# One expert instead of a pair in the spare place of a mixture-of-experts layer

### What does this kernel compute?

```python
E, TOPK = (32, 2)
D, HID, BOT, OUT = (192, 512, 64, 192)
scores = softmax(xt @ gate_w.T)
topk_w, topk_idx = top_k(scores, TOPK)
h = gelu(einsum('nd,edh->enh', xt, W1) + b1)
h = gelu(einsum('enh,ehg->eng', h, W2) + b2)
z = einsum('eng,egb->enb', h, W3) + b3
out_all = einsum('enb,ebo->eno', z, Wl) + bl
y = sum over the two chosen experts of topk_w * out_all
```

### What was edited?

The spare place works on one expert instead of a pair. Its 64 token rows meet 512 inner units, of which one half of the columns of the array takes the first 256 and the other half the last 256; so every product has half the length or there are half as many of them. Of the weights only those of this expert are loaded, in six transfers whose addresses depend on the pair and on the side (first or second expert). The list of extra blocks is kept by expert (32 entries) and holds four numbers for each block: pair, side and two offsets into the biases. The place moves from index 11 to index 12; place 11 is begun in the loop over turns that comes before the unrolled steps, place 12 in these. The core of the diff:

```diff
-XAT = 11
+XAT = 12
...
+            def load_lo_alone(pair, side, s):
+                def piece(part, row, col):
+                    return experts_d[bass.ds(pair, 1), bass.ds(row, 64), bass.ds(col, HID)]\
+                        .rearrange("u p c -> p (u c)")
+                sp.dma_start(ring[0:64, s, FRONT:FRONT + HID], piece(0, side * 0, side * -HID + 2 * HID)).then_inc(s_xlo, 16)
+                sp.dma_start(ring[64:P, s, FRONT:FRONT + HID], piece(1, side * 64, side * HID)).then_inc(s_xlo, 16)
+                sp.dma_start(ring[64:P, s, 2 * HID:MID], piece(1, side * 0 + 64, side * 2 * HID)).then_inc(s_lo[s], 16)
+            def load_mid_alone(pair, side, s):
+                sp.dma_start(ring[:, s, MID:MID + HT * HID],
+                             experts_d[bass.ds(pair, 1), :, bass.ds(side * (HT * HID) + MID, HT * HID)]
+                             .rearrange("u p c -> p (u c)")).then_inc(s_mid[s], 16)
+            def load_hi_alone(pair, side, s):
+                sp.dma_start(ring[:, s, HI:HI + HT * BOT],
+                             experts_d[bass.ds(pair, 1), :, bass.ds(side * (HT * BOT) + HI, HT * BOT)]
+                             .rearrange("u p c -> p (u c)")).then_inc(s_hi[s], 16)
+                sp.dma_start(ring[64:P, s, WC - D:WC],
+                             experts_d[bass.ds(pair, 1), bass.ds(side * 64, 64), WC - D:WC]
+                             .rearrange("u p c -> p (u c)")).then_inc(s_xwl, 16)
...
+            first_pair = sp.value_load(x_pair[:, 0:1], min_val=0, max_val=UNITS - 1)
+            first_side = sp.value_load(x_side[:, 0:1], min_val=0, max_val=1)
+            def load(place, pair_load, alone_load):
+                if place == XAT:
+                    alone_load(first_pair, first_side, place % RING)
+                else:
+                    pair_load(block_at(place), place % RING)
...
+            def copy_1_alone(u):
+                act.wait_ge(l1_ps, u + 1)
+                for n in range(2):
+                    q = slice(64 * n, 64 * n + 64)
+                    last = act.activation(pre1[q, 0:NH], HALF_1[n][q, :], ACT.Copy)
+                last.then_inc(c1_done, 1)
+            def copy_2_alone(u):
+                act.wait_ge(l2_ps, u + 1)
+                act.activation(pre2[:, 0:NH], bank[2][:, 0:NH], ACT.Copy).then_inc(c2_done, 1)
+            def gelu_1_alone(u):
+                act.wait_ge(a1_done, u + 1)
+                act.activation(h1T_[:, 0:NH], hb1[:, 0:NH], ACT.Gelu).then_inc(g1_done, 1)
+            def gelu_2_alone(u, b):
+                act.wait_ge(a2_done, u + 1)
+                act.activation(h2T_[b][:, 0:NH], hb2[:, 0:NH], ACT.Gelu).then_inc(g2_done, 1)
...
-            pairs = cnti[:].rearrange("p (u e) -> p u e", e=2)
             a, b, base, incl = (xtra[:, i, :] for i in range(4))
-            link(dve.tensor_tensor(a, pairs[:, :, 0], pairs[:, :, 1], ALU.max))
-            link(dve.tensor_scalar(a, a, 1.0, -1.0, ALU.max, ALU.add))
+            link(dve.tensor_scalar(a, cnti[:], 1.0, -1.0, ALU.max, ALU.add))
             src, dst, shift = a, b, 1
-            while shift < UNITS:
+            while shift < E:
                 dve.tensor_copy(dst[:, 0:shift], src[:, 0:shift])
-                link(dve.tensor_tensor(dst[:, shift:UNITS], src[:, shift:UNITS], src[:, 0:UNITS - shift], ALU.add))
+                link(dve.tensor_tensor(dst[:, shift:E], src[:, shift:E], src[:, 0:E - shift], ALU.add))
                 src, dst, shift = dst, (incl if dst is b else b), shift * 2
             incl_ = src
             dve.wait_ge(s_late, 32)
             add_bias(0, 0, 0, hb1, bank[3], ta_ps, a1_done)
             rows_in(1, 1)
-            link(dve.tensor_tensor(xtab, incl_[0:1, :].unsqueeze(1).to_broadcast([1, EXTRA, UNITS]),
-                                   iota[0:1, 0:EXTRA].unsqueeze(2).to_broadcast([1, EXTRA, UNITS]), ALU.is_le))
+            link(dve.tensor_tensor(xtab, incl_[0:1, :].unsqueeze(1).to_broadcast([1, EXTRA, E]),
+                                   iota[0:1, 0:EXTRA].unsqueeze(2).to_broadcast([1, EXTRA, E]), ALU.is_le))
             link(dve.tensor_reduce(xcount[:], xtab, AX.X, ALU.add))
-            link(dve.tensor_scalar(xcount[:], xcount[:], float(UNITS - 1), None, ALU.min))
-            dve.tensor_copy(xlist[:, 0:EXTRA], xcount[:])
-            link(dve.tensor_copy(xlist[:, EXTRA:EXTRA + 1], incl_[0:1, UNITS - 1:UNITS]))
+            link(dve.tensor_scalar(chosen[:], xcount[:], float(E - 1), None, ALU.min))
+            link(dve.tensor_scalar(x_pair, chosen[:], 1, None, ALU.logical_shift_right))
+            link(dve.scalar_tensor_tensor(x_side, x_pair, -2.0, chosen[:], ALU.mult, ALU.add))
+            dve.scalar_tensor_tensor(x_b12, x_pair, float(4 * HT), x_side, ALU.mult, ALU.add)
+            dve.scalar_tensor_tensor(x_b3, x_side, float(UNITS), x_pair, ALU.mult, ALU.add)
+            link(dve.tensor_copy(xlist[:, COUNT:COUNT + 1], incl_[0:1, E - 1:E]))
             base = xtra[:, 4, :]
-            dve.memset(base[:, 0:1], 0.0)
-            link(dve.tensor_copy(base[:, 1:UNITS], incl_[:, 0:UNITS - 1]))
-            link(dve.tensor_tensor(base, base, const(C_PAIR), ALU.subtract))
-            for e in range(2):
-                last = dve.tensor_scalar(bext[:].rearrange("p (u e) -> p u e", e=2)[:, :, e], base,
-                                         float(UNITS - 1), float(P), ALU.add, ALU.mult)
-            link(last)
+            dve.memset(base[:, 0:1], float(UNITS - 1) + CAP / P)
+            link(dve.tensor_scalar(base[:, 1:E], incl_[:, 0:E - 1], float(UNITS - 1) + CAP / P, None, ALU.add))
+            link(dve.scalar_tensor_tensor(base, iota, -CAP / P, base, ALU.mult, ALU.add))
+            link(dve.tensor_scalar(bext[:], base, float(P), None, ALU.mult))
...
+            for e in range(2):
+                dve.tensor_copy(b3_up[64:P, e * UNITS:(e + 1) * UNITS], b3[64 * e:64 * e + 64, :])
+            def add_bias_alone(u, at, k, out, bank_, ready, done):
+                dve.wait_ge(ready, u + 1)
+                own = biases[:, bass.ds(at + 2 * HT * k, 2 * HT)].rearrange("p (n j e) -> p j n e", n=2, e=2)[:, :, :, 0]
+                dve.tensor_tensor(out[:, 0:NH].rearrange("p (j n s) -> p j n s", j=2, s=CAP),
+                                  bank_[:, 0:NH].rearrange("p (j n s) -> p j n s", j=2, s=CAP),
+                                  own.unsqueeze(3).to_broadcast([P, 2, 2, CAP]), ALU.add).then_inc(done, 1)
+            def bottle_alone(u, at):
+                dve.wait_ge(l3_ps, u + 1)
+                dve.tensor_scalar(zbd[64:P, 64:P], bank[5][64:P, 0:CAP], b3_up[64:P, bass.ds(at, 1)], None, ALU.add)\
+                    .then_inc(z_done, 1)
...
-            pair = dve.value_load(xlist[0:1, 0:1], min_val=0, max_val=UNITS - 1)
+            own = (dve.value_load(x_b12[:, 0:1], min_val=0, max_val=4 * HT * (UNITS - 1) + 1),
+                   dve.value_load(x_b3[:, 0:1], min_val=0, max_val=2 * UNITS - 1))
...
+            def layer_1_alone(u, s, b, arrived, turn):
+                pe.wait_ge(x_done, u + 1)
+                pe.wait_ge(s_lo[s], arrived)
+                pe.wait_ge(s_xlo, turn * 32)
+                pe.wait_ge(crossed_done, u + 1)
+                for n in range(2):
+                    mm(HALF_1[n][64 * n:64 * n + 64, :], xm[:, b, 0:64],
+                       ring[:, s, FRONT + n * NH:FRONT + n * NH + NH], start=True, stop=False, skip_group_check=True)
+                for n in range(2):
+                    q = slice(64 * n, 64 * n + 64)
+                    weights = crossed[q, b, :] if n == 0 else ring[q, s, TAIL + NH:TAIL + HID]
+                    last = mm(HALF_1[n][q, :], xt[q, b, 64:P], weights, start=False, stop=True, skip_group_check=True)
+                last.then_inc(l1_ps, 1)
+            def hidden_t_alone(u, pre, out_bank, ready, done):
+                pe.wait_ge(ready, u + 1)
+                for j in range(2):
+                    last = tr(out_bank[:, j * P:(j + 1) * P], pre[:, j * P:(j + 1) * P], ident)
+                last.then_inc(done, 1)
+            def layer_2_alone(u, s, arrived):
+                pe.wait_ge(s_mid[s], arrived)
+                pe.wait_ge(g1_done, u + 1)
+                for j in range(2):
+                    for n in range(2):
+                        at_ = j * P + n * 64
+                        for half in range(2):
+                            q = slice(64 * half, 64 * half + 64)
+                            c = MID + (2 * n + j) * HID + half * NH
+                            last = mm(bank[2][q, 0:NH], h1T_[:, at_:at_ + 64], ring[:, s, c:c + NH],
+                                      start=j + n == 0, stop=j + n == 2)
+                last.then_inc(l2_ps, 1)
+            def layer_3_alone(u, s, b, arrived):
+                pe.wait_ge(s_hi[s], arrived)
+                pe.wait_ge(g2_done, u + 1)
+                pe.wait_ge(o_done, u)
+                for j in range(2):
+                    for n in range(2):
```

(116 more changed lines are left out.)

### What did one profiled run look like?

How to read it: one execution, slowest core, us unless ns; L and a number is a source line. 1 busy time by engine, 2 the same in 40 slices (tenths; PEclk the granted TensorE clock), 3 DMA queues, 4 the chain that set the end, 5 groups by cost and what they waited for, 6 DMA issues and landing times.

```text
span 215.6 us, 4145 instructions
## 1 busy us (share of the span) xinstructions
PE 195.0 (90%) x1484; PEld 122.2 (57%) x1484; DVE 120.5 (56%) x388; ACT 88.0 (41%) x215; POOL 41.3 (19%) x67
## 2 busy tenths in 40 slices
PE   7579997898595889999999999999999999999890
PEld 7467653576492343665666566566546446546490
DVE  0227898678855847662453445246796745235472
ACT  2103757463545245453353345345346245323200
POOL 8213510013671067200000000000000000002740
PEclk9999999999669999999999999999999999999997
DMA  5899999998124469999999999999999997110222
GB/s 190 282 402 406 436 367 439 416 402 277 40 73 117 143 216 364 430 409 417 427 420 417 434 421 418 424 424 419 423 412 418 439 423 309 33 58 23 64 47 78
DMA packets 18929, 66.61 MB, mean 309 GB/s; under 512 B 2179, under 2 KB 11169, under 8 KB 16734
## 3 DMA queue, kind: packets, MB, share of 16 engines
q1 hardware_dynamic: 17758, 64.96, 75.8%
q0 software_dynamic: 1152, 1.40, 2.3%
HBM read 60.83 MB, written 6.49 MB: 312 GB/s over the span
## 4 chain that ended last, share of the span: by engine, by line
PE 72%; DVE 12%; issue 5%; DMA 4%; SPq 1%; POOL 1%; ACT 1%; DVEq 0%; POOLq 0%
PE bank L1158 28%; PE bank L1148 8%; PE bank L1136 8%; PE bank L1171 7%; PE bank L1141 5%; DMA xp<-in_xp 4%; PE bank L1177 4%; PE bank L962 2%; DVE prob L872 2%; PE bank L1090 1%; PE bank L1092 1%; PE bank L1018 1%; DVE rsin L632 1%; PE bank L1124 1%; PE bank L1212 1%
## 5 line engine op out<-in xcount | busy, mean ns | idle before, releaser
L1158 PE MATMUL bank<-ring,xp 128*64 128x512 f32 x272 | 63.8, 597 | 1.4 <-ACT xp L539 1.4
L1158 PEld LDWEIGHTS bank<-ring,xp 128*64 128x64 f32 x272 | 27.7, 137 | 23.9 <-issue 15.5
L743 DVE TENSOR_TENSOR xp<-bank,biases 128x512 f32<-128x512 f32 x34 | 23.4, 691 | 26.2 <-PE bank L1148 25.5
L419 POOL DMA_INDIRECT qk_area<-results_d,sl x8 | 8.2, 1020 | 111.7 <-issue 111.7
L535 ACT ACTIVATE xp<-bank 128x512 f32<-128x512 f32 x17 | 10.2, 598 | 39.1 <-PE bank L1158 39.1
L810 DVE COPY wt<-bank 128x192 f32<-128x192 f32 x17 | 6.1, 358 | 33.6 <-PE bank L1177 33.5
L1148 PE MATMUL bank<-cst,xp 128*128 128x128 f32 x136 | 21.3, 280 | 1.4 <-ACT xp L522 1.2
L1148 PEld LDWEIGHTS bank<-cst,xp 128*128 128x128 f32 x136 | 15.4, 140 | 9.2 <-issue 6.6
L1136 PE MATMUL bank<-ring,wt 128*64 128x256 f32 x136 | 18.4, 391 | 1.4 <-DVE xt L738 1.4
L539 ACT ACTIVATE xp<-xp 128x512 f32<-128x512 f32 x17 | 10.7, 630 | 18.4 <-DVE xp L743 18.4
L522 ACT ACTIVATE xp<-bank 128x256 f32<-128x256 f32 x34 | 11.2, 382 | 10.3 <-PE bank L1141 10.0
(11 more groups left out here) (204 smaller groups left out, 323.8 us busy)
## 6 DMA issues: line engine op xcount, KB each, us to landing
ring<-in_experts SPq DMA_DIRECT2D x17, 2048.0 KB, 12.4
ring<-in_experts SPq DMA_DIRECT2D x17, 768.0 KB, 12.7
ring<-in_experts SPq DMA_DIRECT2D x17, 352.0 KB, 8.4
slots_d<-blank SPq DMA_DIRECT2D x2, 1536.0 KB, 23.2
xp<-in_xp SPq DMA_DIRECT2D x4, 384.0 KB, 8.4
kx<-slots_d SPq DMA_DIRECT2D x16, 96.0 KB, 10.1
results_d<-wt SPq DMA_DIRECT2D x14, 96.0 KB, 7.2
wt<-in_wt SPq DMA_DIRECT2D x1, 576.0 KB, 4.0
```

Of the source, the lines that this page charges most:

```text
L743: dve.tensor_tensor(out[:].rearrange("p (k s) -> p k s", s=CAP), bank_[:].rearrange("p (k s) -> p k s", s=CAP), pair_bias(pair, k).to_broa ...
L1158: last = mm(bank[2][q, :], h1T[:, k, q], ring[:, s, c:c + HID], start=k == 0, stop=k == HT - 1)
```

### How fast was the old version?

| what | value |
|---|---|
| time, median of 3 runs | 217.83 us (216.93 to 220.33) |
| time of the profiled execution | 217.43 us |
| span of the profiled execution | 215.6 us |
| busy: TensorE products, weight loads | 195.0 us (90%), 122.2 us (57%) |
| busy: VectorE, ScalarE, GpSimd | 120.5 us (56%), 88.0 us (41%), 41.3 us (19%) |
| chain that ended last | TensorE 72%, VectorE 12%, issue 5%, DMA 4% |
| mean granted TensorE clock | 0.978 |
| loads of expert weights | 17 of 2048 KB, 17 of 768 KB, 17 of 352 KB |
| landing of the 2048 KB load | 12.4 us after issue |

### Did it help?

New time over old: 0.9881, so faster.

The changed kernel takes 215.48 us (median of 20 runs, 213.39 to 218.40) against 218.07 us for the kernel before (20 runs, 216.41 to 221.11). The ratio is 0.9881, with a 95% interval from 0.9855 to 0.9908. That is 2.0 to 3.2 us of 218.07 us.

A forecast was written before the change was run, and what follows sets the result against it. TensorE was taken to set the pace. Savings of 3.25 us at the spare place, less 0.1 to 0.3 us for the longer list, gave about 3.0 us net: 217.83 to 214.8 us, range 213.2 to 216.8.

The forecast's parts named there:

- The halved loads: Weights loaded for the spare place fall by half; as TensorE doesn't wait for loads, that alone gives nothing.
- products come one after the other: From 75 us on, TensorE's longest wait is 0.7 us, so time taken from it at the spare place comes off the end.
- layer 2: Spare place: 16 records, 256 long instead of 512, take about 2.0 us instead of 3.58 us, saving 1.56 us.
- layer 1: Spare place: half the products, so half of 1.01 and 0.59 us is saved, 0.80 us.
- two sets of transposes: Spare place: both sets are halved, at 0.44 us each, saving 0.44 us.
- layer 3: Spare place: half the products, so half of 0.90 us is saved, 0.45 us.
- layer 4 and the transposes behind it: Spare place: layer 4 stays as it was, with no saving counted.
- The longer list: VectorE, ahead of the third place's rows: about 1.3 us more work against 1.24 us idle, so 0.1 to 0.3 us shows.
- The way to a slower end: Both experts of the overflowing pair overflow; the skipped end loop runs once, some 20 us, about 235 us; no chance given.

### Why was the prediction right, and which of its terms were off?

The kernel became faster by 1.2% (ratio 0.9881, 0.9855 to 0.9908; 218.07 to 215.48 us). The prediction had 214.8 us, or 1.4%, from 213.2 to 216.8 us.

The cause is TensorE's own work at the spare place. From the first product of layer 1 of the third place to the first sum with gathered rows the kernel took 128.79 us before and 125.88 us after, 2.91 us less. With TensorE's products shortened alone at the later place, and all loads and the other engines' work as before, this stretch took 125.90 and 125.89 us in two kernels. Their ratios were 0.9954 and 0.9853; the profiled execution of the first lost 1.58 us to a lower clock ahead of the stretch and 0.67 us to a late gather behind it. With the change in, but TensorE's products at full number and length, it took 128.80 us and the ratio was 1.0012. The halved loads give nothing: with the rest of the pair's weights loaded again the stretch took 125.87 us. Neither does the later place: moved alone, the stretch took 128.79 us, the ratio 1.003 (0.9989 to 1.0071).

The prediction argued that products come one after the other there without a wait for another engine beyond 0.7 us, and that so a microsecond taken from TensorE comes off the end. That step held: with 1.70 us put back into layer 2 alone, the way from the first product of layer 1 to VectorE's last sum grew by 1.70 us (142.36 to 144.06).

The sum was 3.25 us and came out at 2.91 us. It came that near in part by luck: two terms were too large by 0.36 and 0.16 us, and two too small by 0.14 and 0.05 us. Term by term, from the chains of waits before and after:

| term | predicted | measured | from the rows |
|---|---|---|---|
| layer 2 | 1.56 us | 1.70 us | 3.58 to 1.88 |
| layer 1 | 0.80 us | 0.44 us | 1.01 to 0.58, 0.59 to 0.58 |
| two sets of transposes | 0.44 us | 0.43 to 0.44 us | 0.44 to 0.22, 0.59 to 0.37 |
| layer 3 | 0.45 us | 0.29 us | 0.90 to 0.61 |
| layer 4 and the transposes behind it | 0 | 0.05 us | 0.52 + 0.44 to 0.33 + 0.58 |

- Layer 2: the prediction took the 0.126 us per record of layer 1 for products of 256 columns. The 16 records took 1.88 us, 0.118 us each. So the saving was 0.14 us larger. That the price of a record doesn't halve with its length held: half of 3.58 us would be 1.79 us. The groups of 4, 8 and 16 records of this form took 0.58, 1.01 and 1.88 us. That is, as an estimate from these three, 0.11 us a record and 0.15 us a group; twice the price of eight counts the 0.15 us twice.
- Layer 1 is the term that was most off, 0.36 us too large, 0.29 us of it in one place. The prediction halved the products with 64 rows along with the others. But a pair's four such products stand on four quadrants of the array, two halves of its rows by two of its columns, and run at the same time; one expert's two stand on two quadrants, and the other two are empty. Four take 0.59 us (eight records), two take 0.58 us. With two more products put on the empty quadrants the group took 0.59 us instead of 0.58, and the first records of the four started within 0.02 us of each other, each 0.43 us long. Halving work that ran side by side saved nothing. The Trainium skill, in "TensorEngine Tiling (Array Packing)", under "Key Properties", has such tiles of the array run independently of one another; by that the time is that of the longest tile and not of the number of products, and this trace agrees with its 0.59 and 0.58 us. The rest, 0.07 us, is in the products with 128 rows: four records took 0.58 us, and half the price of eight is 0.51 us.
- Layer 3 kept 0.61 of 0.90 us with half its products, 0.16 us more than the prediction had. A pair's first four products are on one half of the array's columns and the last four on the other. In the trace of the kernel before, the first record of layer 3 starts at 172.99 us. A second row of records, with the same spacing, starts at 173.28 us, while three of the first row are still to come (173.33, 173.39 and 173.45 us). So the two halves overlap, and leaving one out saves only the 0.29 us between their starts. This is a reading of start times; no run took it apart.
- Transposes: the prediction had 0.44 us for both sets; the second takes 0.59 us in the rows before. Each still lost 0.22 us, so the term held.

The longer list was put at 1.3 us more on VectorE, against 1.24 us of idle time ahead of the third place's rows, so that 0.1 to 0.3 us would show. The block took 4.03 us before and 5.38 us after, 1.35 us more; the idle time is used up, and the way from layer 1 of the first place to layer 1 of the third took 11.45 us before (66.36 to 77.81) and 11.56 us after (65.22 to 76.78): 0.11 us shows. The same way took 11.57, 11.58 and 11.57 us in three more kernels with the list by expert (the changed kernel with layer 2 long again, with all loads back, and with all of TensorE's products back). It took 11.44 us in two with the list by pair (the place moved alone, and the shorter products with four quadrants). This term held. No run changed the list by itself.

The way to a slower end, a second block in the list by expert and a turn of the loop at the end, did not happen: the profile after has 16 loads of 2048 KB and one of 1024 KB, and no more.

2.91 less 0.11 us is 2.80 us, inside the 2.0 to 3.2 us of the measured interval. The two profiled executions differ by more, 215.6 and 211.6 us of span. Of these 4.0 us, 1.14 us is that the first place began earlier in the one after (65.22 and 66.36 us), ahead of all changed work. Most of it stands already at the first products of the embedding that waited for the input, 12.55 us after and 13.66 us before. Three kernels with the same code as after up to the first place began it at 65.91, 66.57 and 66.70 us.

### What carries over to other kernels?

Where the chain of waits is one engine's products end to end, time taken from them can count in full, as 1.70 us of layer 2 did here, and transfers that shrink with them for nothing; putting each back by itself tells the two apart. Before a count of products is halved in a sum, look which of them run side by side on different parts of the array: leaving half of these out saved nothing here where they ran fully side by side, and only the difference of their starts where they overlapped. Where executions start unevenly, compare a stretch of the chain between two fixed instructions beside the ratio: here it agreed within 0.03 us (125.87 to 125.90) between four kernels whose ratios went from 0.9853 to 0.9954.

### What did the hardware show that was not expected?

- Four products with 64 rows and 64 columns of weights, 256 long, took 0.59 us on the four quadrants of the array, and two of them 0.58 us.
- Transposes, which use the whole array, took longer behind products that use a part of it. Four took 0.44 us behind layer 4 of a pair (128 columns of weights) and 0.58 us behind that of the spare place (64 columns); behind the 64-row products of layer 1 they took 0.59 us, and two took 0.37 us there instead of 0.22 us. The difference is about 0.15 us each time, as much as the part of a group above that doesn't go with its records. No run changed this alone.
- With TensorE's products shortened at a place near the end, one execution had its clock fall once more near 72 us, some 85 us ahead of that place: the mean granted clock was 0.58 from 72 to 76 us, most of it at 1.2 GHz, where the kernel before had 1.00 (2.4 GHz), and the first layer 2 took 5.23 us instead of 3.65 us. In the 4 us ahead of it TensorE had been busy for 1.96 us there and for 1.81 us in the kernel before, where the clock stayed. What sets it off stays open. The ratio of that kernel was 0.9954, and 0.9853 for the one that differed from it by two more products at that place and whose profiled execution had no such fall; how many of the timed runs had the fall was not seen.
- The gather at the end (rows of the earlier places fetched from DRAM) is nearly as late as TensorE: in three of the six experiments VectorE waited 0.67, 0.72 and 0.19 us for its last transfer, which took 3.34, 3.38 and 2.82 us in the chain of waits, and in the others it didn't wait. A larger gain in the places before may end there.
